# A transformer layer over small graphs: MLP in pairs of graphs, first product placed among the attention products, written-out engine orders

## The diff under test

The MLP is cut into four pairs of graphs (256 tokens) where there were two blocks of four. The up products of the first two pairs (graphs 0 to 3) stand among the attention products of graphs 5 to 7; their sums are copied by ScalarE from PSUM into `pre`, which lies over the raw weights' memory, so that gelu can read them later. Those of the third pair are bound to the end of the last scores. Query, key and value tiles exist once per pair instead of twice in turn; the softmax works in place in two buffers (`pw`) instead of three single ones, the transposed weights have two buffers in SBUF and one PSUM bank in place of two. `Wq` is loaded from SyncE's queue, and there are 16 warm-up matmuls for 23. Every engine's list is written out call by call.

```diff
-    BG = 4
-    LEAD = 4
-    HB = 4
-    WARM = (10, 7, 3, 3)
+    EARLY = 2
+    HB = 8
+    NB = 2
+    WARM = (10, 3, 1, 2)
...
+        pre = mlp_raw[:, :, :].rearrange("p i (f t) -> p i f t", f=FT)
...
-        q_sb = sb("q_sb", [P, 2, KT, T2])
+        q_sb = sb("q_sb", [P, PAIRS, KT, T2])
...
-        z_neg = sb("z_neg", [P, HEADS, S])
-        e_sb = sb("e_sb", [P, HEADS, S])
-        p_sb = sb("p_sb", [P, HEADS, S])
+        pw = sb("pw", [P, NB, HEADS, S])
...
-        pt_ps = [bank[6 + k][:, :].rearrange("p (h q) -> p h q", h=HPT) for k in range(KT)]
+        pt_ps = bank[6][:, :].rearrange("p (h q) -> p h q", h=HPT)
...
+        UP_BANKS = ((0, 7, 0, 7), (7, 0, 7, 0), (2, 3, 4, 5), (2, 3, 4, 5))
+        Y_BANKS = ((0, 7), (6, 1), (0, 7), (6, 1))
...
             sp.dma_start(cols[:, :], columns).then_inc(cols_in, 16)
+            load_wide(qkv_raw[:, Q, :, :], wq, qkv_in[Q])
             load_pair(1)
...
+            def up_out(i, c):
+                act.wait_ge(up_mm, FT // 2 * i + c + 1)
+                act.wait_ge(mlp_lo_done, CHUNKS * (i + 1))
+                nc.scalar.activation(pre[:, i, 2 * c:2 * c + 2, :], halves_of(UP_BANKS[i][c]), ACT.Copy)\
+                    .then_inc(pre_done, 1)
...
             def scores_out(g, k):
-                if g > 0:
-                    dve.wait_ge(e_done, HEADS * (g - 1) + HPT * (k + 1))
+                if g >= NB:
+                    dve.wait_ge(pt_mm, 2 * (g - NB) + k + 1)
...
+            def up(i, c):
+                pe.wait_ge(mlp_lo_done, CHUNKS)
+                pe.wait_ge(n2_lo_done, i + 1)
...
+                elif i == 2:
+                    pe.wait_ge(z_done, HEADS * G)
...
+                for f in (2 * c, 2 * c + 1):
+                    outs = slice(f * P, (f + 1) * P)
+                    terms = [(a, b, k) for k in range(KT)
+                             for a, b in ((w1_hi, n2_hi), (w1_lo, n2_hi), (w1_hi, n2_lo))]
+                    for n, (a, b, k) in enumerate(terms):
+                        mm = nc.tensor.matmul(up_ps(i, f), a[:, k, outs], b[:, i, k, :],
+                                              start=(n == 0), stop=(n == len(terms) - 1))
+                mm.then_inc(up_mm, 1)
...
+            weights_transposed(5, 0)
+            scores(7)
+            out_projection(4)
+            weights_transposed(5, 1)
+            up(0, 0)
+            up(0, 1)
+            up(0, 2)
+            weighted_values(5)
+            weights_transposed(6, 0)
+            transposed_2(1)
+            up(0, 3)
+            weights_transposed(6, 1)
+            out_projection(5)
+            up(1, 0)
+            up(1, 1)
+            up(1, 2)
+            weights_transposed(7, 0)
+            weighted_values(6)
+            up(1, 3)
+            transposed_2(2)
+            weights_transposed(7, 1)
+            out_projection(6)
+            down(0, 0)
+            weighted_values(7)
+            down(0, 1)
+            down(0, 2)
+            out_projection(7)
+            up(2, 0)
+            up(2, 1)
+            down(0, 3)
...
```

More of the change, by code:

```diff
@@ L352, in _ @@
             lower_half(1)
-            for i in range(1, PAIRS):
-                masks(i)
+            masks(1)
+            masks(2)
+            masks(3)
             normalise(0, 0)
             normalise(0, 1)
+            mlp_lower(0)
+            inv_std(3)
+            lower_half(2)
             add_out_bias(0)
[L358 to L373, removed]
+            normalise(1, 0)
+            normalise(1, 1)
+            normalise(2, 0)
+            add_out_bias(1)
+            normalise(2, 1)
+            mlp_lower(1)
+            normalise(3, 0)
+            lower_half(3)
+            normalise(3, 1)
+            normalise(4, 0)
+            inv_std2(0)
+            add_out_bias(2)
+            normalise(4, 1)
+            normalise(5, 0)
+            mlp_lower(2)
+            mlp_lower(3)
+            normalise(5, 1)
+            inv_std2(1)
+            mlp_lower(4)
+            normalise(6, 0)
+            normalise(6, 1)
+            mlp_lower(5)
+            mlp_lower(6)
+            mlp_lower(7)
             inv_std2(2)
-            mlp_lower(G - 2)
-            mlp_lower(G - 1)
-            inv_std2(3)
+            normalise(7, 0)
+            normalise(7, 1)
+            add_out_bias(3)
             add_mlp_bias(0)
             add_mlp_bias(1)
+            inv_std2(3)
+            add_mlp_bias(2)
+            add_mlp_bias(3)
         @block.scalar
@@ L487, in _ @@
-            out_weights_hi()
[L488 to L512, removed]
-                exps(g + 1, range(last, HEADS))
+            keys_out(0, [1])
@@ new lines, in _ @@
+            queries_out(0, [1])
+            transposed_out(1)
+            exps(0, 0, 8)
+            keys_out(1)
+            out_weights_hi()
+            queries_out(1)
+            weights_out(0)
+            transposed_out(2)
+            exps(1, 0, 8)
+            exps(2, 0, 4)
+            heads_hi(0)
+            exps(2, 4, 8)
+            weights_out(1)
+            exps(3, 0, 1)
+            keys_out(2)
+            queries_out(2)
+            exps(3, 1, 4)
+            weights_out(2)
@@ new lines, in _ @@
+            heads_hi(1)
+            exps(3, 4, 6)
+            transposed_out(3)
+            exps(3, 6, 8)
+            exps(4, 0, 4)
+            weights_out(3)
+            exps(4, 4, 5)
+            heads_hi(2)
+            exps(4, 5, 7)
+            keys_out(3)
+            exps(4, 7, 8)
+            exps(5, 0, 4)
+            queries_out(3)
+            heads_hi(3)
+            exps(5, 4, 6)
+            weights_out(4)
+            exps(5, 6, 8)
+            exps(6, 0, 5)
+            heads_hi(4)
@@ L515, in _ @@
+            n2_out(0)
+            weights_out(5)
+            exps(6, 5, 8)
+            exps(7, 0, 3)
+            up_out(0, 0)
+            exps(7, 3, 7)
+            up_out(0, 1)
+            up_out(0, 2)
+            weights_out(6)
+            heads_hi(5)
+            n2_out(1)
+            up_out(0, 3)
+            exps(7, 7, 8)
             nc.scalar.activation(early[:, 1:2], ident[:, 0:1], ACT.Gelu)
-            heads_hi(G - 2)
-            weights_out(G - 1)
             gelu(0, 0)
+            up_out(1, 0)
@@ L519, in _ @@
             gelu(0, 1)
-            heads_hi(G - 1)
-            for f in range(2, FT):
-                gelu(0, f)
-                if f >= 5 and f < FT - 1:
-                    n2_out(1, f - 5)
-            for f in range(FT):
-                gelu(1, f)
+            gelu(0, 2)
+            up_out(1, 1)
+            weights_out(7)
+            heads_hi(6)
+            up_out(1, 2)
+            up_out(1, 3)
+            n2_out(2)
+            heads_hi(7)
+            gelu(0, 3)
+            gelu(0, 4)
@@ new lines, in _ @@
+            gelu(0, 5)
+            gelu(0, 6)
+            gelu(0, 7)
+            gelu(1, 0)
+            gelu(1, 1)
+            n2_out(3)
+            gelu(1, 2)
+            gelu(1, 3)
+            gelu(1, 4)
+            gelu(1, 5)
+            gelu(1, 6)
+            gelu(1, 7)
+            gelu(2, 0)
+            gelu(2, 1)
+            gelu(2, 2)
+            gelu(2, 3)
+            gelu(2, 4)
+            gelu(2, 5)
+            gelu(2, 6)
+            gelu(2, 7)
+            gelu(3, 0)
@@ L529, in _ @@
+            gelu(3, 1)
+            gelu(3, 2)
+            gelu(3, 3)
+            gelu(3, 4)
+            gelu(3, 5)
+            gelu(3, 6)
+            gelu(3, 7)
         @block.vector
@@ L651, in norm_2 @@
                 dve.wait_ge(rstd2_done, i + 1)
-                if 2 * i >= BG:
-                    dve.wait_ge(t2_mm, KT * (2 * i // BG))
-                for g in (2 * i, 2 * i + 1):
-                    last = nc.vector.tensor_scalar(nx2[:, g % BG, :], xs[:, g, :], mv2[:, g, 0:1],
+                if i > 1:
+                    dve.wait_ge(t2_mm, i - 1)
+                for j in range(2):
+                    g = 2 * i + j
+                    last = nc.vector.tensor_scalar(nx2[:, i % 2, j, :], xs[:, g, :], mv2[:, g, 0:1],
@@ new lines, in _ @@
+            mlp_upper(1)
+            weights_out(0)
+            reciprocals(1, 0)
+            values_out(1)
+            scores_out(2, 0)
+            scores_out(2, 1)
+            pair_norm(3)
+            reciprocals(1, 1)
+            out_weights_lo()
+            reciprocals(2, 0)
+            heads_lo(0)
+            scores_out(3, 0)
+            reciprocals(2, 1)
+            residual(0)
+            weights_out(1)
+            scores_out(3, 1)
+            scores_out(4, 0)
+            reciprocals(3, 0)
@@ new lines, in _ @@
+            heads_lo(1)
+            scores_out(4, 1)
+            weights_out(2)
+            upper_half(3)
+            mlp_upper(2)
+            reciprocals(3, 1)
+            residual(1)
+            values_out(2)
+            stats_2(0)
+            reciprocals(4, 0)
+            scores_out(5, 0)
+            heads_lo(2)
+            stats_2(1)
+            variances_2(0)
```

(217 more changed lines are left out.)

428 lines of the change are left out of this document (155 added, 273 removed).

## What the kernel has to compute

```python
B, S, H = x.shape                      # 64 graphs, 128 tokens, 256 columns; 8 heads of 32; D_FF 1024
nx = _layernorm(x, ln1_g, ln1_b)
q = (nx @ Wq + bq).reshape(B, S, HEADS, HEAD_DIM)   # k, v likewise
scores = jnp.einsum('bqhd,bkhd->bhqk', q, k) / np.sqrt(HEAD_DIM)
scores = jnp.where(adj_mask[:, None, :, :], scores, NEG)
attn = jax.nn.softmax(scores, axis=-1)
out = jnp.einsum('bhqk,bkhd->bqhd', attn, v).reshape(B, S, H)
x = x + (out @ Wo + bo)
nx = _layernorm(x, ln2_g, ln2_b)
mlp = jax.nn.gelu(nx @ W1 + b1, approximate=False) @ W2 + b2
return x + mlp
```

## Where the time went without the edit

| what | value |
|---|---|
| median of 3 runs | 118.6 us (117.97 to 118.98) |
| profiled execution | 117.99 us, span 116.2 us on the slowest core (others 113.2 to 114.8) |
| busy, share of the span | TensorE 103.1 us (89%), VectorE 79.7 (69%), ScalarE 70.1 (60%), GpSimd 52.1 (45%) |
| chain that ended last | TensorE 45%, VectorE 21%, ScalarE 10%, issue 8%, DMA 7%, GpSimd 5% |

### Its profile

One profiled execution on the slowest core, in us unless ns is written; L12 is line 12 of the kernel. 1 busy time (PEld: TensorE's weight loads), 2 busy tenths in 40 slices (PEclk: granted clock), 3 DMA queues, 4 the chain that ended last, 5 costly groups with the idle time before them and its releaser, 6 DMA issues.

```text
span 116.2 us, 2642 instructions; the slowest of 8 cores (113.2 to 116.2 us)
## 1 busy us (share of the span) xinstructions
PE 103.1 (89%) x878; PEld 90.9 (78%) x878; DVE 79.7 (69%) x281; ACT 70.1 (60%) x212; POOL 52.1 (45%) x54
## 2 busy tenths in 40 slices
PE   4993999986999899979479959999999999999981
PEld 4993889865988687959378737999989989999980
DVE  0534698667899999879989999899972242222251
ACT  2404377989976979796869985456644444444400
POOL 2201655875939499937942997197100000000000
PEclk9999769999999999999999999999999999999999
DMA  3969889200000000000000000000000004100014
GB/s 84 248 112 287 327 249 275 56 0 3 0 6 0 0 6 3 0 3 6 3 0 0 6 0 0 0 3 0 6 0 0 0 0 151 35 0 0 0 42 138
DMA packets 5341, 5.94 MB, mean 51 GB/s; under 512 B 464, under 2 KB 5072, under 8 KB 5328
## 3 DMA queue, kind: packets, MB, share of 16 engines
q1 hardware_dynamic: 4640, 5.12, 14.7%
q10 hardware_dynamic: 688, 0.66, 2.2%
HBM read 4.73 MB, written 1.05 MB: 50 GB/s over the span
## 4 chain that ended last, share of the span: by engine, by line
PE 45%; DVE 21%; ACT 10%; issue 8%; DMA 7%; POOL 5%; ACTq 1%; DVEq 0%; POOLq 0%
PE bank L972 18%; PE bank L952 16%; DMA qkv_raw<-in_wq 7%; ACT e_sb L439 5%; DVE z_neg L594 4%; PE bank L787 4%; DVE mlp_hi L636 3%; DVE nx L655 2%; PE bank L816 2%; POOL p_sb L309 2%; DVE stats L640 2%; ACT nt_sb L401 2%; DVE oT_lo L614 2%; DVE xs L625 2%; PE bank L823 1%
## 5 line engine op out<-in xcount | busy, mean ns | idle before, releaser
L439 ACT ACTIVATE e_sb<-z_neg,min_z 128x128 f32<-128x128 f32 x64 | 24.9, 396 | 5.5 <-DVE min_z L594 3.8
L672 DVE TENSOR_TENSOR h_lo<-h_sb,h_hi 128x512 fp32r<-128x512 f32 x16 | 13.5, 851 | 17.5 <-ACT h_sb L477 17.5
L473 ACT ACTIVATE h_hi<-bank,cols 128x512 fp32r<-128x512 f32 x16 | 11.0, 690 | 18.7 <-PE bank L952 9.5
L309 POOL TENSOR_TENSOR p_sb<-e_sb,rinv 128x512 f32<-128x512 f32 x16 | 16.9, 1062 | 8.2 <-DVE rinv L602 8.1
L972 PE MATMUL bank<-mlp_hi,h_hi 128*128 128x256 f32 x64 | 18.2, 284 | 0.3 <-DVE h_lo L672 0.3
L972 PE MATMUL bank<-mlp_hi,h_lo 128*128 128x256 f32 x64 | 18.1, 283 | 0.0
L972 PE MATMUL bank<-mlp_lo,h_hi 128*128 128x256 f32 x64 | 18.1, 282 | 0.0
L594 DVE CUSTOM_DVE_ANT_0 z_neg<-bank,mask_add 128x128 f32<-128x128 f32 x64 | 14.3, 284 | 0.0
L972 PEld LDWEIGHTS bank<-mlp_hi,h_hi 128*128 128x128 f32 x64 | 12.1, 189 | 1.1 <-DVE h_lo L672 0.6
L952 PE MATMUL bank<-n_hi,mlp_hi 128*128 128x512 f32 x32 | 12.9, 404 | 0.0
L952 PE MATMUL bank<-n_lo,mlp_hi 128*128 128x512 f32 x32 | 12.6, 393 | 0.0
(11 more groups left out here) (80 smaller groups left out, 228.6 us busy)
## 6 DMA issues: line engine op xcount, KB each, us to landing
mlp_raw<-in_w SPq DMA_DIRECT2D x2, 1024.0 KB, 12.0
xs<-in_x SPq DMA_DIRECT2D x3, 256.0 KB, 9.2
out<-xs SPq DMA_DIRECT2D x1, 512.0 KB, 3.0
out<-xs SPq DMA_DIRECT2D x4, 128.0 KB, 1.7
qkv_raw<-in_wk ACTq DMA_DIRECT2D x1, 256.0 KB, 3.5
qkv_raw<-in_wq ACTq DMA_DIRECT2D x1, 256.0 KB, 8.7
qkv_raw<-in_wv SPq DMA_DIRECT2D x1, 256.0 KB, 8.4
wo_sb<-in_wo SPq DMA_DIRECT2D x1, 256.0 KB, 10.5
```

The lines of the kernel that those rows point to most:

```text
L309: nc.gpsimd.tensor_tensor(p_sb[:, hs, :], e_sb[:, hs, :], rinv[:, hs].unsqueeze(2).to_broadcast([P, HPT, S]), ALU.mult).then_inc(p_done, 1)
L439: nc.scalar.activation(e_sb[:, h, :], z_neg[:, h, :], ACT.Exp, bias=min_z[:, h:h + 1], scale=-1.0, accum_out=sums[:, h:h + 1]).then_inc(e_ ...
L473: nc.scalar.activation(h_hi[:, n % HB, :], h_ps(t, f)[:, :], ACT.Gelu, bias=b1_cols[:, f:f + 1]).then_inc(h_hi_done, 1)
L672: nc.vector.tensor_tensor(h_lo[:, n % HB, :], h_sb[:, f % 2, :], h_hi[:, n % HB, :].bitcast(FP32), ALU.subtract).then_inc(h_lo_done, 1)
```

## Timing with the edit

Faster: a run takes 6.2% less time than it did.

The changed kernel takes 111.17 us (median of 4 runs, 110.97 to 111.40) against 118.5 us before: a ratio of 0.938, with a 95% interval of 0.934 to 0.943. Some executions run some per cent longer at a lower clock on one die, whatever the kernel; ratios leave them out, while medians and ranges of a run are over all its executions. The profiled execution took 111.17 us with a span of 109.4 us on the slowest core; before, 117.99 and 116.2. In the kernel after, L1059 is an up product, L1078 a down product, L893 an output projection or a value product, L921 and L927 key and query products, L998 the transposed attention weights, L1011 the weighted values.

A forecast was written before the change was run, and what follows sets the result against it. It took no single engine as bound up to 73 us, and TensorE, almost without a gap, from there. 118.6 less 8 behind the attention, plus 3.5 for its later end, plus about 0.7 for stalls gave 114.8 us, range 111.5 to 118.6.

The forecast's parts named there:

- The step of the work behind the attention: Behind the last output projection: 45 half-size products remain, 32.4 us against about 40, a gain of some 8 us.
- The price of the split: Up products on TensorE: cutting 512 columns to 256 costs about 0.06 us per old product, 0.9 us in all.
- One reading: Kernel before, ahead of the last output projection: some five of the sixteen up products, 6.9 us, stand there.
- The step that failed: Kernel start: loading the query weights from another queue, with keys first, may give up to 1 us.
- The 0.7 us for new stalls: Written-out engine lists: new stalls in the fixed orders add about 0.7 us.
- The feared wait for the weight split on GpSimd: Last attention products wait behind both weight splits; with ScalarE's copies, attention ends 9 to 10 us later, time 120.5 us.
- the feared second wait, for ScalarE's copies: Last attention products also wait for ScalarE's copies, so TensorE stands still twice; time 120.5 us with the GpSimd wait.
- the term of 3 to 4 us: Attention end: comes 3 to 4 us later, with added ScalarE copies (5.5 us), one more gelu product's worth and earlier VectorE work.

## Looking back

### Why the prediction was right in direction and 3.6 us too high

It forecast 114.8 us, with 111.5 to 118.6 as range, for 118.6 before; measured were 111.17 us. Forecast gain 3.8 us, measured 7.3 against 118.5. Its sum was 118.6, less 8 for work taken away from behind the attention, plus 3.5 for a later end of the attention, plus 0.7 for new stalls.

**Main cause.** Products of the MLP were moved from behind the attention into its last part, where TensorE had waited for softmax, residual and head outputs. With the old start put back the changed kernel took 112.83 us, against 117.9 for the kernel before, run beside it: 5 us of the gain do not need the new start. In the profiled executions of these two the work behind the last output projection fell by 8.0 us (32.4 for 40.4), while the attention stretch ahead of it grew by only 3.3 us (58.5 for 55.2), since TensorE idled 3.2 us in it instead of 6.6. With the new start the place of this idle time can be read: up to the first early product both kernels run as many matmuls in 38.7 us with 3.9 us idle, and behind it TensorE idles 0.2 us instead of 2.7. So the new orders gain nothing where no moved work stands; the idle time is gone where it stands. The slowest cores are no exception in this: between the first key product and the end of the last output projection, TensorE idled 7.2 to 7.8 us on the four cores of the kernel before with a mean clock of 0.995 or more, and 4.2 to 5.0 us on all eight of the changed kernel. Taking the work away again points the same way, but its size can't be read from it: with early work cut back to ten half-size up products and no early down product the changed kernel took 121.96 us, with no early up products 129.8 us, and the kernel before without its own 126.8; each of these also brought waits of its own arrangement and a lower clock.

**The step of the work behind the attention was right.** It said that 45 half-size products would remain, some 8 us less than before; measured 8.1. The price of the split was put at 0.06 us per old up product; it is 0.05. One reading was off without harm: the kernel before had four and a half up products among the attention (6.2 us), not five (6.9), so the work added there was 7.4 us and not 6.8.

**The step that failed is the start.** The forecast named it, as "up to 1 us" for the query weights' other queue, and gave it no term in its sum. On the slowest cores the first key product came 3.1 us earlier (8.44 for 11.55 us). With the old start put back the last output projection ended 2.7 us later than in the kernel before (75.97 for 73.25), nearly the forecast's 3 to 4; with the new start it ended 1.3 us later (74.53). In time the old start cost 1.7 us (112.83 for 111.17), or 2.5 us by the ratios to the kernel before run beside each. The forecast saw the query weights' DMA in the chain and took TensorE's beginning from there, 12.45 us, which is the first product with query weights; it did not ask what the first key product, at 11.55 us, had waited for.

Two changes stand behind the earlier start in the traces, and the runs do not part them. On the slowest core ScalarE stood waiting for the query weights, which landed at 10.3 us, ahead of taking the transposed tokens out. On four other cores of the same execution TensorE did not wait for ScalarE; there its own list, with 23 warm-up matmuls, held the first transposes until 8.3 to 8.9 us; with 16 they start at 6.6 to 7.7 us. The forecast priced neither.

**The 0.7 us for new stalls** had nothing in its place. The feared wait for the weight split on GpSimd came once, for 0.9 us, inside the attention, whose later end it is part of; the feared second wait, for ScalarE's copies, did not come. A copy took 592 ns against the forecast's 0.69 us, and ScalarE was busy 51.8 of 60.2 us, yet TensorE waited for it only 0.8 us in one place, long before the copies. So the term of 3 to 4 us came out near what the old start shows by luck: it leaned on the copies, while the attention grew because 3.9 us of TensorE's idle time lie ahead of the first up product, which itself waited for the weight split at 53.11 us, out of the moved work's reach.

With measured terms the sum is 8.1 less behind the attention and 1.3 for its later end: 6.8 us, the difference of the two profiled executions (117.99 and 111.17). The other 0.5 us is that the profiled execution of the kernel before lay below its median.

**The clock had no term either.** On the slowest core of the kernel before, the granted clock was 0.74 from 11.55 to 18.03 us, behind the wait for the query weights; in the changed kernel it was 1.00 in every stretch of the slowest core. Three more cores of that execution fell to 0.66 to 0.69 between 55 and 60 us, among the last attention products, but their spans (113.2 to 114.1 us) are no longer than those of the four at full clock (113.4 to 114.8). Over the executions compared (those of the kernel before beside the experiments), 68 of 120 core spans of the kernel before had a mean clock under 0.995; of the changed kernel 1 of 32. The cores at 0.995 or more went from 114.35 to 108.5 us (medians), a gain of 5.85 us, while the time, which goes by the slowest core, went from 117.8 us (the median of these executions) to 111.17, by 6.6 us.

**Of the parts that change little:** with two query, key and value tiles in turn instead of one per pair the changed kernel took 111.11 us. The new start alone, in the kernel before, gave 1.5 us on cores with a mean clock of 0.995 or more (112.8 for 114.35 us) and nothing in the time (118.35 us, ratio 1.000); why the slowest cores did not gain stays open. On one that was traced, TensorE met a wait of 2.5 us further on and its clock fell to 0.50. The softmax in two buffers and the single PSUM bank for the transposed weights were not tested apart.

### What to carry to other kernels

Where a stage of dense matmuls follows a stage in which TensorE waits for others in turn, count the idle time of the second behind the point where work of the first is ready, and that work: here 7.4 us more products among the attention lengthened that stretch by 4.9 us (3.3 with the old start) and shortened the rest by 8.1. Give the start a term of its own: ask what the bottleneck's first real instruction waits for, on more than one core, and look both for a DMA wait ahead of it in another engine's order and for filler ahead of it in its own. And price a hole in TensorE's list by more than its length: in the runs with early work taken out the matmuls after it ran at the lower clock.

### What the runs showed of the hardware

TensorE's granted clock fell after stretches in which it did little and rose again while it was busy. With the early up products moved out it was busy 0.29 of 4 us (52 to 56), was granted 0.50, which is 1.2 of 2.4 GHz, from 56 to 68 us, then means of 0.93 and 0.57 over the next two stretches of 4 us, and 1.00 from 76 us on, while it was busy 45.4 of 51 us. In the kernel before it was busy 0.45 of 2 us (10 to 12) and granted 0.50 from 14 to 16 us. The Trainium skill ("TensorE: Matmul & The Clock Gate", Part 1) describes the same two levels, set by how busy the engine has lately been; these traces agree, with 0.50 and 1.00.

The price beside the hole itself: with early work cut back to ten half-size up products, 960 matmul instructions took 104.0 us of busy time instead of 100.0.

All eight cores running dense matmuls did not lower the clock: from 74.53 to 106.83 us the slowest core of the kernel after was granted 1.00 at a busy share of 32.26 in 32.30 us, and the mean clock of that execution was 0.998 to 1.000 on all cores. The Trainium skill states on the same page, in the note on the peak-current limiter in Part 1, that a die goes to 13/16 of the clock (1.95 GHz) once three of its cores run dense matmuls; the profiled execution does not show it, and here the measurement decides. Another execution, of the kernel before, had mean clocks of 0.83 to 0.87 on the four cores of one die (121.89 us); no trace of it was kept, so whether that is the same limit stays open.
